# Two LSTM recurrences: cell and state remainder by a VectorE scan, the forget gate first

**Profiler page.** How to read it: one execution, slowest core, us unless ns; L and a number is a source line. 1 busy time by engine, 2 the same in 40 slices (tenths; PEclk the granted TensorE clock), 3 DMA queues, 4 the chain that set the end, 5 groups by cost and what they waited for, 6 DMA issues and landing times. The chain is left out here.

```text
span 4659.6 us, 178669 instructions
## 1 busy us (share of the span) xinstructions
PE 3019.0 (65%) x65505; PEld 2470.5 (53%) x65507; DVE 2700.2 (58%) x20738; ACT 1687.0 (36%) x10194; POOL 310.1 (7%) x662
## 2 busy tenths in 40 slices
PE   7969999999999999984444444444444444266386
PEld 3358888888888888873333333333333334166232
DVE  1267777777777777774555555555555555411287
ACT  1055555555555555552222222222222221011043
POOL 5000000000000000000000000000000000444300
PEclk8755555555555555555555555555555555555586
DMA  2010000000000000002000000000000000032000
GB/s 67 0 78 0 0 0 0 0 0 0 0 0 0 0 0 0 0 1 37 0 0 0 0 0 0 0 0 0 0 0 0 0 0 2 14 72 58 13 0 11
DMA packets 77975, 41.25 MB, mean 9 GB/s; under 512 B 64928, under 2 KB 72160, under 8 KB 76896
## 3 DMA queue, kind: packets, MB, share of 16 engines
q1 hardware_dynamic: 55361, 31.38, 2.5%
q10 hardware_dynamic: 17952, 4.46, 0.4%
q0 software_dynamic: 4608, 4.73, 0.4%
HBM read 23.60 MB, written 16.95 MB: 9 GB/s over the span
## 5 line engine op out<-in xcount | busy, mean ns | idle before, releaser
L461 PE MATMUL z_ifg_dec<-h_hi_dec,U 128*128 128x4 f16 x9909 | 441.6, 168 | 1062.6 <-DVE h_hi_dec L512 1062.6
L461 PEld LDWEIGHTS z_ifg_dec<-h_hi_dec,U 128*128 128x128 bf16 (+1 forms) x9909 | 350.4, 106 | 1169.2 <-DVE h_hi_dec L512 1169.2
L494 DVE SCALAR_TENSOR_TENSOR prods_dec<-gates_dec 128x8 f32<-128x8 f32 x1101 | 183.9, 167 | 601.2 <-ACT gates_dec L482 601.2
L482 ACT ACTIVATE gates_dec<-z_ifg_dec 128x12 f32<-128x12 f32 x1101 | 198.2, 180 | 885.5 <-PE z_ifg_dec L461 885.5
L461 PE MATMUL z_ifg_fwd<-h_hi_fwd,U 128*128 128x4 f16 x9909 | 442.1, 168 | 99.4 <-DVE h_hi_fwd L512 0.2
L461 PE MATMUL z_ifg_bwd<-h_hi_bwd,U 128*128 128x4 f16 x9909 | 440.6, 168 | 53.3 <-issue 2.0
L461 PEld LDWEIGHTS z_ifg_fwd<-h_hi_fwd,U 128*128 128x128 bf16 (+1 forms) x9909 | 351.7, 106 | 174.8 <-DVE h_hi_fwd L512 174.7
L461 PEld LDWEIGHTS z_ifg_bwd<-h_hi_bwd,U 128*128 128x128 bf16 (+1 forms) x9909 | 349.4, 105 | 143.8 <-DVE h_hi_bwd L512 106.6
L487 ACT ACTIVATE tanh_c_fwd<-gates_fwd 128x4 f32<-128x4 f32 x1101 | 226.5, 206 | 393.8 <-DVE gates_fwd L499 393.8
L487 ACT ACTIVATE tanh_c_bwd<-gates_bwd 128x4 f32<-128x4 f32 x1101 | 226.3, 206 | 393.3 <-DVE gates_bwd L499 393.3
L487 ACT ACTIVATE tanh_c_dec<-gates_dec 128x4 f32<-128x4 f32 x1101 | 225.9, 205 | 390.7 <-DVE gates_dec L499 390.7
(11 more groups left out here) (350 smaller groups left out, 9045.3 us busy)
## 6 DMA issues: line engine op xcount, KB each, us to landing
raw<-slots SPq DMA_DIRECT2D x68, 128.0 KB, 2.3
slots<-zeros SPq DMA_DIRECT2D x8, 1024.0 KB, 10.6
answers<-res ACTq DMA_DIRECT2D x34, 128.0 KB, 2.1
gamma<-in_L_tok_d_gamma_batched SPq DMA_DIRECT2D x8, 512.0 KB, 8.2
expert_w<-in_L_ffn_W SPq DMA_DIRECT2D x1, 2048.0 KB
slots<-XN,slot POOLq DMA_INDIRECT x72, 2.1
got<-answers,slot POOLq DMA_INDIRECT x72, 2.4
out_h<-R SPq DMA_DIRECT2D x4, 256.0 KB
```

Of the source, the lines that this page charges most:

```text
L461: return pe.matmul(out, U[part][:, g * H:(g + 1) * H], h[:, :], start=False, stop=last, skip_group_check=True)
L482: act.activation(self.gates[:, 0:3 * B], self.z_ifg_of(k), ACT.Tanh, scale=1.0 / Z_SCALE).then_inc(self.gates_done, 1)
L494: dve.scalar_tensor_tensor(self.prods[:, :], self.gates[:, 0:2 * B], 1.0, self.gates[:, 2 * B:4 * B], ALU.add, ALU.mult).then_inc(self.pro ...
```

**Timings so far.**

| what | value |
|---|---|
| time, median of three runs | 4654.65 us |
| the profiled execution: its time, its span | 4661.3 us, 4659.6 us |
| busy, share of the span: TensorE | 3019.0 us, 65% |
| VectorE | 2700.2 us, 58% |
| ScalarE | 1687.0 us, 36% |
| GpSimd | 310.1 us, 7% |
| mean granted TensorE clock | 0.531 of full speed |
| idle of TensorE in the decoder before its first product of a step, released by VectorE's high part (L512) | 1062.6 us, over 1101 steps |
| idle of ScalarE in the decoder before tanh of the gates (L482), released by TensorE | 885.5 us |
| idle of VectorE in the decoder before the products (L494), released by ScalarE | 601.2 us |

**Reference program.**

```python
def _lstm(xWb, U, reverse=False, return_sequences=False):
    def step(carry, xw):
        h, c = carry
        z = xw + h @ U
        i, f, g, o = jnp.split(z, 4, axis=-1)
        i, f, g, o = sigmoid(i), sigmoid(f), tanh(g), sigmoid(o)
        c = f * c + i * g
        h = o * jnp.tanh(c)
        return ((h, c), h)
    ...
h_fwd = _lstm(x @ Wf + bf, Uf, reverse=False)
h_bwd = _lstm(x @ Wb + bb, Ub, reverse=True)
latent = concatenate([h_fwd, h_bwd])          # 2 x 128
dec = _lstm(latent repeated over T @ Wd + bd, Ud, return_sequences=True)
return dec @ Wo + bo
```

**Patch.** The class of a recurrence's instructions is replaced (new names in parentheses).

- TensorE's order in a step: the products with the high part for f, i and g (all but one), then f's product with the low part, whose end is signalled by itself; then the rest of i and g, then all of o. ScalarE makes tanh in up to three pieces: f, then i and g, then o. In the encoder (`shared`) i, g and o lie in one PSUM bank, and their tanhs wait until o's products are done.
- The cell: one scalar_tensor_tensor of 4 elements makes (tanh f + 1) times half the old cell (`dve_forget`; the half, `dve_half`, is an instruction of its own, after the cell). Then one tensor_tensor_scan over 12 elements (`dve_cell`), three per sequence, gives the new cell: multipliers 0, tanh i, g and addends 1, 1, the forget product; so ((0·s + 1)·i + 1)·g + forget.
- The low part of h: one tensor_tensor_scan over 12 elements (`dve_low`), which makes the float32 product again and subtracts the high part. It waits for the high part, no longer for h in full. The encoder's steps no longer write h in full; the decoder's do, for its history.
- Signals of two producers that meet at one VectorE instruction count on one semaphore. The decoder's cell is written to PSUM, the encoder's to SBUF.
- The layer norms take their semaphores from a set made once; their work is as before.

```diff
+class ScanStream:
+    def __init__(self, nc, ctx, tag, reverse=False, shared=False):
         def sb(name, shape, dt=F32):
             return ctx.enter_context(nc.sbuf_tensor(name + tag, shape, dt))
         def sem(name):
             return ctx.enter_context(nc.semaphore(name + tag))
-        self.reverse = reverse
-        self.gates = sb("gates", [P, 4 * B])
-        self.out_gate = sb("out_gate", [P, B])
-        self.prods = sb("prods", [P, 2 * B])
+        def banks(name):
+            return [ctx.enter_context(nc.psum_tensor(f"{name}{i}{tag}", [P, BANK], F32)) for i in range(2)]
+        self.reverse, self.shared = reverse, shared
+        self.forget = sb("forget", [P, B])
+        self.cell_by = sb("cell_by", [P, B, 3])
+        self.cell_add = sb("cell_add", [P, B, 3])
+        self.cell = sb("cell", [P, B, 3]) if shared else \
+            ctx.enter_context(nc.psum_tensor("cell" + tag, [P, BANK], F32))[:, 0:3 * B].rearrange("p (b k) -> p b k", k=3)
+        self.c_half = sb("c_half", [P, B])
+        self.out_by = sb("out_by", [P, B, 3])
+        self.out_sub = sb("out_sub", [P, B, 3], F16)
+        self.out_rest = sb("out_rest", [P, B, 3], F16)
         self.out_scaled = sb("out_scaled", [P, B])
-        self.tanh_c = sb("tanh_c", [P, B])
-        self.h_full = sb("h_full", [P, B])
-        self.h_hi = sb("h_hi", [P, B], F16)
-        self.h_lo = sb("h_lo", [P, B], F16)
-        self.z_ifg = [ctx.enter_context(nc.psum_tensor(f"z_ifg{i}{tag}", [P, BANK], F32)) for i in range(2)]
-        self.z_o = [ctx.enter_context(nc.psum_tensor(f"z_o{i}{tag}", [P, BANK], F32)) for i in range(2)]
...
+        self.z_f = banks("z_f")
+        self.z_ig = banks("z_ig")
+        self.z_o = self.z_ig if shared else banks("z_o")
...
     def pe_step(self, pe, U, t, k):
-        ifg, o = self.z_ifg_of(k), self.z_o_of(k)
+        i_out, f, g_out, o = (self.z_of(k, g) for g in range(GATES))
+        high, low = self.out_sub[:, :, 2], self.out_rest[:, :, 2]
         def product(out, g, part, h, last):
-            return pe.matmul(out, U[part][:, g * H:(g + 1) * H], h[:, :], start=False, stop=last,
-                             skip_group_check=True)
+            return pe.matmul(out, U[part][:, g * H:(g + 1) * H], h, start=False, stop=last, skip_group_check=True)
         pe.wait_ge(self.hi_ready, t + 1)
-        for g in range(3):
-            for part in (2, 1, 0):
-                product(ifg[:, g * B:(g + 1) * B], g, part, self.h_hi, False)
-        product(o, 3, 2, self.h_hi, False)
+        for out, g, parts in ((f, 1, (2, 1, 0)), (i_out, 0, (2, 1, 0)), (g_out, 2, (2, 1))):
+            for part in parts:
+                product(out, g, part, high, False)
         pe.wait_ge(self.lo_ready, t + 1)
-        for g in range(3):
-            ins = product(ifg[:, g * B:(g + 1) * B], g, 0, self.h_lo, True)
-        ins.then_inc(self.ifg_ready, 1)
-        for part in (1, 0):
-            product(o, 3, part, self.h_hi, False)
-        ins = product(o, 3, 0, self.h_lo, True)
-        ins.then_inc(self.o_ready, 1)
+        product(f, 1, 0, low, True).then_inc(self.f_ready, 1)
+        product(g_out, 2, 0, high, False)
+        product(i_out, 0, 0, low, True)
+        ins = product(g_out, 2, 0, low, True)
+        if not self.shared:
+            ins.then_inc(self.ig_ready, 1)
+        for part in (2, 1, 0):
+            product(o, 3, part, high, False)
+        product(o, 3, 0, low, True).then_inc(self.o_ready, 1)
     def act_step(self, act, t, k):
-        act.wait_ge(self.ifg_ready, t + 1)
-        act.activation(self.gates[:, 0:3 * B], self.z_ifg_of(k), ACT.Tanh,
-                       scale=1.0 / Z_SCALE).then_inc(self.gates_done, 1)
-        act.wait_ge(self.o_ready, t + 1)
-        act.activation(self.out_gate[:, :], self.z_o_of(k), ACT.Tanh, scale=1.0 / Z_SCALE).then_inc(self.o_done, 1)
-        act.wait_ge(self.c_done, t + 1)
-        act.activation(self.tanh_c[:, :], self.gates[:, 3 * B:4 * B], ACT.Tanh, scale=0.5)\
-           .then_inc(self.tanh_done, 1)
-    def dve_prods(self, dve, t):
-        dve.wait_ge(self.gates_done, t + 1)
-        dve.scalar_tensor_tensor(self.prods[:, :], self.gates[:, 0:2 * B], 1.0, self.gates[:, 2 * B:4 * B],
-                                 ALU.add, ALU.mult).then_inc(self.prods_done, 1)
+        act.wait_ge(self.f_ready, t + 1)
+        act.activation(self.forget[:, :], self.z_of(k, 1), ACT.Tanh, scale=1.0 / Z_SCALE)\
+           .then_inc(self.forget_inputs, 1)
+        act.wait_ge(self.ig_ready, t + 1)
+        act.activation(self.cell_by[:, :, 1:3].rearrange("p b g -> p g b"),
+                       self.z_of(k, 0, 2 * B).rearrange("p (g b) -> p g b", b=B), ACT.Tanh,
+                       scale=1.0 / Z_SCALE).then_inc(self.cell_inputs, 1)
+        if not self.shared:
+            act.wait_ge(self.o_ready, t + 1)
+        act.activation(self.out_by[:, :, 1], self.z_of(k, 3), ACT.Tanh, scale=1.0 / Z_SCALE)\
+           .then_inc(self.o_done, 1)
+        act.wait_ge(self.cell_done, t + 1)
+        act.activation(self.out_by[:, :, 2], self.cell[:, :, 2], ACT.Tanh, scale=0.5).then_inc(self.state_inputs, 1)
+    def dve_forget(self, dve, t):
+        dve.wait_ge(self.forget_inputs, 2 * (t + 1))
+        dve.scalar_tensor_tensor(self.cell_add[:, :, 2], self.forget[:, :], 1.0, self.c_half[:, :],
+                                 ALU.add, ALU.mult).then_inc(self.cell_inputs, 1)
     def dve_cell(self, dve, t):
-        dve.wait_ge(self.prods_done, t + 1)
-        dve.scalar_tensor_tensor(self.gates[:, 3 * B:4 * B], self.prods[:, B:2 * B], 0.5, self.prods[:, 0:B],
-                                 ALU.mult, ALU.add).then_inc(self.c_done, 1)
+        dve.wait_ge(self.cell_inputs, 2 * (t + 1))
+        dve.tensor_tensor_scan(self.cell[:, :, :].rearrange("p b k -> p (b k)"),
+                               self.cell_by[:, :, :].rearrange("p b k -> p (b k)"),
+                               self.cell_add[:, :, :].rearrange("p b k -> p (b k)"), 0.0, ALU.mult, ALU.add)\
+           .then_inc(self.cell_done, 1)
     def dve_out(self, dve, t):
         dve.wait_ge(self.o_done, t + 1)
-        dve.tensor_scalar(self.out_scaled[:, :], self.out_gate[:, :], 1.0, H_SCALE, ALU.add, ALU.mult)\
-           .then_inc(self.scaled_done, 1)
-    def dve_state(self, dve, t, full=None):
-        full = self.h_full[:, :] if full is None else full
-        dve.wait_ge(self.tanh_done, t + 2)
-        dve.wait_ge(self.scaled_done, t + 2)
-        dve.tensor_tensor(self.h_hi[:, :], self.out_scaled[:, :], self.tanh_c[:, :], ALU.mult)\
+        dve.tensor_scalar(self.out_scaled[:, :], self.out_by[:, :, 1], 1.0, H_SCALE, ALU.add, ALU.mult)\
+           .then_inc(self.state_inputs, 1)
+    def dve_half(self, dve, t):
+        if self.shared:
+            dve.wait_ge(self.cell_done, t + 1)
+        else:
+            dve.wait_ge(self.state_inputs, 2 * (t + 2))
+        dve.tensor_scalar(self.c_half[:, :], self.cell[:, :, 2], 0.5, None, ALU.mult).then_inc(self.forget_inputs, 1)
+    def dve_state(self, dve, t):
+        dve.wait_ge(self.state_inputs, 2 * (t + 2))
+        dve.tensor_tensor(self.out_sub[:, :, 2], self.out_scaled[:, :], self.out_by[:, :, 2], ALU.mult)\
            .then_inc(self.hi_ready, 1)
-        dve.tensor_tensor(full, self.out_scaled[:, :], self.tanh_c[:, :], ALU.mult).then_inc(self.full_done, 1)
-    def dve_low(self, dve, t, full=None):
-        full = self.h_full[:, :] if full is None else full
-        dve.wait_ge(self.full_done, t + 2)
-        dve.tensor_tensor(self.h_lo[:, :], full, self.h_hi[:, :], ALU.subtract).then_inc(self.lo_ready, 1)
+    def dve_full(self, dve, full):
+        dve.tensor_tensor(full, self.out_scaled[:, :], self.out_by[:, :, 2], ALU.mult).then_inc(self.full_done, 1)
+    def dve_low(self, dve, t):
+        dve.wait_ge(self.hi_ready, t + 2)
+        dve.tensor_tensor_scan(self.out_rest[:, :, :].rearrange("p b k -> p (b k)"),
+                               self.out_by[:, :, :].rearrange("p b k -> p (b k)"),
+                               self.out_sub[:, :, :].rearrange("p b k -> p (b k)"), 0.0, ALU.mult, ALU.subtract)\
+           .then_inc(self.lo_ready, 1)
...
-    streams = [Stream(nc, ctx, "_fwd", False), Stream(nc, ctx, "_bwd", True)]
+    streams = [ScanStream(nc, ctx, "_fwd", False, True), ScanStream(nc, ctx, "_bwd", True, True)]
...
             bwd.dve_state(dve, t - 1)
-            fwd.dve_prods(dve, t)
+            fwd.dve_forget(dve, t)
             bwd.dve_low(dve, t - 1)
             fwd.dve_cell(dve, t)
             fwd.dve_out(dve, t)
+            fwd.dve_half(dve, t)
             fwd.dve_state(dve, t)
-            bwd.dve_prods(dve, t)
+            bwd.dve_forget(dve, t)
             fwd.dve_low(dve, t)
             bwd.dve_cell(dve, t)
             bwd.dve_out(dve, t)
+            bwd.dve_half(dve, t)
 
         time_loop(dve, step, ENC_BODY)
-        bwd.dve_state(dve, T - 1)
-        for s in streams:
-            dve.wait_ge(s.full_done, T + 1)
```

(125 more changed lines are left out.)

**After the run.** Faster: a run takes 4.4% less time than it did.

The changed kernel takes 4449.96 us (median; 4448.85 to 4455.51), the kernel before took 4654.47 us beside it: a ratio of 0.9561, 95% interval 0.9544 to 0.9577, or 204.5 us less. It was predicted at 4468 us.

The account below looks back on a forecast made before the run. A chain of single instructions, not a busy engine, was taken to bound both recurrences. Per step 0.13 us off, about 0.05 back, 0.08 net: decoder 99 us, encoder 88; 4654.65 - 187 is about 4468 us, range 4370 to 4610.

Parts of the forecast that it names:

- the chain of hand-overs: Both recurrences: a chain of single instructions bounds each step, no busy engine; 1.618 us a decoder step, 1.651 in the encoder.
- The low part: In each step it waits for the high part, not for h in full, so starts 0.08 us earlier.
- Tanh of f: In each step it starts behind one product with the low part, not three, about 0.05 us earlier.
- The scans: Two scans per step, 12 elements one behind the other: 0.02 to 0.03 us more each, giving back about 0.05.
- The strongest way to the other side: Each scan, twice on the chain, costs 0.12 us more: 0.11 us a step lost, about 4897 us; slower given 0.13.
- The cell in PSUM: Cell's way through PSUM taken as even; decoder gain put at 0.09 us a step, encoder 0.08.

**Why the prediction was right.**

- **The main cause** is a shorter chain inside each step, in two places. The state h is kept in two 16-bit parts, high and low, and each step's products need both. Now tanh of the forget gate starts behind one product with the low part and not behind three, and the low part waits for the high part and not for h in full. From the high part to the first product with the low part a decoder step took 0.508 us and now takes 0.463, from there to the first tanh 0.263 and now 0.204 (averages over some 600 steps, from start to start); that is 0.104 of the 0.111 us by which the step got shorter. Both places lie on the chain: with the low part alone put back behind h in full the kernel took 4600.35 us, with tanh of f alone put back behind the other gates' products 4654.03, with both 4743.3, against 4449.96. That the last is above the 4654.47 us of before does not make the two worth 293 us: with the new order of products a late tanh of f waits for four of them, where the old tanh waited for three.
- **What bounds the kernel.** The prediction said that no engine's busy time bounds the recurrences, but the chain of hand-overs. That held: VectorE got 244 us and ScalarE 351 us more work, and a step went from 1.646 to 1.570 us in the encoder and from 1.618 to 1.507 in the decoder, 206 us over 1101 steps each. TensorE is shown busy for 1598 of 1700 us in the encoder, but its products are not the bound either: with the same products and only the signal for f later the encoder's step took 1.676 us.
- **The low part: 0.08 us a step earlier predicted, 0.065 to 0.068 measured**, from the high part's start to its own. The first product with it starts only 0.045 (decoder) to 0.05 (encoder) earlier: the low part's scan takes 0.18 us where the subtraction took 0.16, and TensorE is not free for it any earlier, since f's low product follows the last product with the high part without a gap. (Put back behind h in full it cost 0.066 to 0.069 a step, 150 us, in the new order of products.)
- **Tanh of f: 0.05 predicted, 0.059 in the decoder and 0.04 to 0.055 in the encoder measured.** This term held. Undoing it cost more, 0.081 in the decoder and 0.106 in the encoder, since it then waits for three more products and not two, and since in the encoder the low part, which stands behind the other direction's forget product in VectorE's program, came 0.045 later with it.
- **The scans: 0.02 to 0.03 each predicted, together 0.05 given back; about 0.02 each measured in the encoder.** No row of a scan stood behind this term. The scans took 0.167 to 0.192 us where instructions on 4 to 8 elements took 0.16 to 0.17. What the low part's scan gives back is the 0.02 just named. The cell's scan follows the forget product as the old sum followed the products (in the decoder 0.199 us after it, 0.201 before); from that product to tanh of the cell the encoder then takes 0.02 longer. In the decoder, behind a scan into PSUM, tanh starts 0.029 later and is 0.03 shorter, so that there the cell's scan cost nothing on the whole. No run took a scan back alone. The strongest way to the other side, a scan 0.12 us longer, did not come.
- **The cell in PSUM: taken as even, with 0.01 a step to its credit in the decoder.** No row stood behind the 0.01. Against the kernel before it came out even, as just said. Against a scan into SBUF it is worth 33 us, or 0.026 a step in the trace: with the decoder's cell put back in SBUF the kernel took 4483.17 us. Tanh of the cell takes 0.176 us from PSUM and 0.206 from SBUF, and the scan's longer write put off tanh by 0.008.
- **Not seen in the prediction: the shared semaphores.** It gave them no price. Against the kernel before they gain nothing that was measured, but they keep what the new order gains: with a semaphore for each producer the kernel took 4763.13 us, as VectorE, with more waits in its program, stood still for 3.3 us in each turn of the encoder's loop and lost 0.083 us in each encoder step beside that.

The time came out within 18 us, and that is not luck in the main: each term of the sum was met within 0.02 us a step, small errors to both sides partly cancel in the encoder (0.076 us gained where 0.08 was predicted), and the 18 us lie in the decoder, which gained 0.111 us a step where 0.09 was predicted, since tanh from PSUM made up for the cell's scan and tanh of f gained 0.059. What luck there is lies in the scans' price, which was set without a row.

**What to carry to other kernels.**

In a recurrence whose engines all have idle time, look for the instruction that waits for several results and ask which of them it needs first: one more tanh on ScalarE, and in the decoder one more instruction on VectorE, were worth it here, since the first of three results could go on 0.04 to 0.06 us earlier in a step. Undo each part alone and all together: here the parts' costs added up in the decoder and overlapped in the encoder. And compare the undone step with the step of the kernel before: an undone part need not be back where it was (here four products were waited for, not three), and then its cost is not what the change gained. When an edit adds instructions to an unrolled loop, waits included, look at the packets of the instruction queue and at idle time with the releaser "issue" before blaming the edit itself.

**What the runs showed of the hardware that was not expected.**

- A second wait on three VectorE instructions of a step was free in the decoder (1.506 us a step against 1.507) and cost 0.083 us a step in the encoder, where two recurrences share VectorE: there the scan of the forward cell started 0.26 us after the forget product instead of 0.20. In the encoder the two that this scan waits for, tanh of i and g and the forget product, ended within 0.02 us of each other; in the decoder tanh of i and g ended 0.1 us ahead. Whether that is the reason was not tried.
- Three added waits in a recurrence's step turned a loop without instruction traffic into one with 5 packets and a standstill of 3.3 us in each turn. With a shorter loop ahead of it the decoder's unchanged loop began to do the same (2.80 us at the start of a turn), so the loop's own length does not decide alone; only its place in the program had changed. The Trainium skill, "Runtime: NRT & Kernel Launch", section "Instruction fetch mechanics", says that a taken branch whose target is not in the window of two pages that an engine holds forces a fetch before execution can go on. The 337 added packets and the standstill once a turn agree with it; what the loops' addresses were was not looked at.
- ScalarE's tanh of 4 elements took 0.03 us less from PSUM than from SBUF, while VectorE's scan into PSUM took 0.192 us against 0.167 to 0.183 into SBUF; with both, the decoder's step was 0.026 us shorter.
